# Shared-weight norm from TensorE products of each block with itself, standard form of the first similarities on two engines, x of batch 0 loaded first

### What is the reference?

```python
# graph attention over ctx: B=4, N=512, 128 features, 4 heads
sim = einsum('bhnd,bhmd->bnm', Q, K) / (sqrt(d) * H)
threshold = top_k(sim, int(n * 0.3))[0][:, :, -1:]
A = sigmoid(sim) * (sim >= threshold)
A = (A + swapaxes(A, -1, -2)) * 0.5
x = x + (1 - gamma) * layernorm(x) + gamma * A
# mixture of experts on z = layernorm(x): 8 experts of width 352, 2 per token
shared = silu(z @ sw1) * (z @ sw3) @ sw2          # width 704
x = x + routed(z) + shared
```

### Which lines change?

The load of ctx for batch 0 is now followed by the x tiles of batch 0, and sw1 and sw3 come after these. The transfer queue no longer waits for the squares before it loads experts. The squares of sw1 and sw3 are no longer made by ScalarE: TensorE multiplies each of 44 blocks of 128 columns with itself and adds all in one PSUM bank, and VectorE sums the diagonal. ScalarE keeps the gate's squares. Two of the four similarity tiles of batch 0 are put in standard form by VectorE, two by ScalarE. The statistics of the last x tile, the diagonal, the total and the scale move to later halvings, and GpSimd makes `blend(0)` ahead of `norm(0)`.

```diff
--- before.py
+++ after.py
@@ -241,6 +241,9 @@
         EZ, EH, EHT, EY = 0, 1, 5, 6
 
         W2_JUNK = 3
+
+        GRAM = 5
+        KEEP_DVE, KEEP_ACT = (0, 1), (2, 3)
         W2_SQUARED = {5: (0, 1), 6: (2, 3, 4), 7: (5,), 8: (6, 7)}
 
         EXP_TOP, EXP_BACK = 204 << 23, 50 << 23
@@ -313,8 +316,7 @@
             sp.dma_start(gam[:, 0:1], gamma[:].broadcast_to([P, 1])).then_inc(sm("gamma_in"), 16)
 
             def load_batch(b):
-                if b == 0:
-                    sp.dma_start(c_in, ctxt[b].rearrange("(t p) d -> p t d", p=P)).then_inc(sm(f"ctx_in{b % 2}"), 16)
+                if b == 1:
                     for a, w in enumerate((sw1, sw3)):
                         by_chunk = w.rearrange("(k p) i -> p k i", p=P)
                         sp.dma_start(sw13_in[:, :, a * FULL:(a + 1) * FULL], by_chunk[:, :, 0:FULL]).then_inc(sm("sw13_in"), 16)
@@ -324,13 +326,13 @@
                         sp.wait_ge(sm(f"res_out{t}"), 16 * (b - 1))
                     sp.dma_start(x1[b % 2][:, t, :], x[b, t * P:(t + 1) * P]).then_inc(sm(f"x_in{b % 2}"), 16)
 
+            sp.dma_start(c_in, ctxt[0].rearrange("(t p) d -> p t d", p=P)).then_inc(sm("ctx_in0"), 16)
             load_batch(0)
             load_batch(1)
             sp.wait_ge(sm("w_turned"), 1)
             full = FS // P
             sp.dma_start(sw2_sb[:, 0:full, :], sw2[0:full * P].rearrange("(c p) n -> p c n", p=P)).then_inc(sm("sw2_in"), 16)
             sp.dma_start(sw2_sb[0:FS - full * P, full, :], sw2[full * P:FS]).then_inc(sm("sw2_in"), 16)
-            sp.wait_ge(sm("squared"), 3)
 
             def load_expert(n):
                 g = LOADED[n]
@@ -478,9 +480,9 @@
             for b in range(B + 1):
                 if b < B:
                     standard(b)
+                    blend(b)
                     if b == 0:
                         norm(0)
-                    blend(b)
                 if b == 2:
                     norm(1)
                 for step_at in range(STEPS):
@@ -573,7 +575,7 @@
                 act.copy(gT, bank(ctx_bank(b) + 1)).then_inc(sm("g_done"), 1)
 
             def keep_sims(b):
-                for t in range(NT):
+                for t in range(NT) if b else KEEP_ACT:
                     act.wait_ge(sm("sim_made"), NT * b + t + 1)
                     if b:
                         act.wait_ge(sm("masked"), NT * b)
@@ -609,21 +611,15 @@
                         act.wait_ge(sm("s_up"), SC * (b - 1))
                     act.copy(zT[b % 2][:, 0, k, :], bank(k)).then_inc(sm("zT_high"), 1)
 
-            def square_shared():
-                act.wait_ge(sm("sw13_in"), 64)
-                for a in range(2):
-
-                    act.activation(w13_sb[:, (2 + a) * KC * FS:(3 + a) * KC * FS], w13_sb[:, a * KC * FS:(a + 1) * KC * FS], ACT.Square,
-                                   accum_out=wsq[:, a:a + 1]).then_inc(sm("squared"), 1)
-                act.activation(w13_sb[:, 4 * KC * FS:4 * KC * FS + KC * E], gwT[:].rearrange("p k e -> p (k e)"), ACT.Square,
-                               accum_out=wsq[:, 2:3]).then_inc(sm("squared"), 1)
+            def square_gate():
+                act.activation(A[:, 0, 0:KC * E], gwT[:].rearrange("p k e -> p (k e)"), ACT.Square, accum_out=wsq[:, 1:2]).then_inc(sm("squared"), 1)
 
             def square_expert(n):
                 g = LOADED[n]
                 act.wait_ge(sm(f"w13_in{n % 4}"), 16 * (n // 4 + 1))
                 act.wait_ge(sm("sw_low"), lows(SC - 1))
                 if n:
-                    act.wait_ge(sm("squared"), 3 + n)
+                    act.wait_ge(sm("squared"), 1 + n)
                 act.activation(w13_in[:, 0], w13_in[:, g + 1], ACT.Square, accum_out=wsq[:, 3 + g:4 + g]).then_inc(sm("squared"), 1)
 
             def square_w2(e):
@@ -666,7 +662,8 @@
 
             keep_ctx(0)
             keep_g(0)
-            square_shared()
+            act.wait_ge(sm("w_ev"), 2)
+            square_gate()
             keep_sims(0)
             for i in range(HALVINGS):
                 count(0, i)
@@ -804,11 +801,25 @@
             link(dve.tensor_scalar(gam[:, 2:3], gam[:, 1:2], -0.5, 0.5, ALU.mult, ALU.add))
             dve.tensor_scalar(gam[:, 3:4], gam[:, 1:2], 0.125, 0.125, ALU.mult, ALU.add).then_inc(sm("gamma_made"), 1)
 
-            def stats1(b):
+            def stats1(b, tiles=range(NT)):
                 dve.wait_ge(sm(f"x_in{b % 2}"), 16 * NT * (b // 2 + 1))
-                for t in range(NT):
+                for t in tiles:
                     link(dve.bn_stats(st1[:, t, :], x1[b % 2][:, t, :]))
                     dve.bn_aggr(mv1[:, t, :], st1[:, t, :]).then_inc(sm("stats1"), 1)
+
+            def keep_first():
+
+                dve.wait_ge(sm("standard_set"), 1)
+                for t in KEEP_DVE:
+                    dve.wait_ge(sm("sim_made"), t + 1)
+                    dve.tensor_scalar(S[:, t, :], bank(t), sc3[:, RS, t:t + 1], sc3[:, BIAS, t:t + 1], ALU.mult, ALU.add).then_inc(sm("sim_done"), 1)
+
+            def square_shared():
+
+                dve.wait_ge(sm("gram_made"), 1)
+                dve.wait_ge(sm("squared"), 1)
+                link(dve.tensor_tensor(A[:, 1, 0:P], bank(GRAM)[:, 0:P], ident[:], ALU.mult))
+                link(dve.tensor_reduce(wsq[:, 0:1], A[:, 1, 0:P], AX.X, ALU.add))
 
             def sim_stats(b):
                 for t in range(NT):
@@ -936,8 +947,8 @@
 
             def sum_squares(which):
                 if which < 2:
-                    parts = wsq[:, 3:3 + 2 * E] if which else wsq[:, 0:3]
-                    dve.wait_ge(sm("squared"), (0, 3)[which] + parts.shape[1])
+                    parts = wsq[:, 3:3 + 2 * E] if which else wsq[:, 0:2]
+                    dve.wait_ge(sm("squared"), 1 + (2 * E if which else 0))
                 else:
                     parts = w2sq[:].rearrange("p e c -> p (e c)")
                     dve.wait_ge(sm("w2_squared"), E * FC)
@@ -1159,14 +1170,19 @@
                                   ALU.subtract).then_inc(sm("zgT_done"), 1)
 
             sim_stats(0)
-            stats1(0)
+            stats1(0, range(NT - 1))
+            keep_first()
             start_halving(0)
-            sum_squares(0)
             for i in range(HALVINGS):
                 halve(0, i)
                 if i == 0:
+                    stats1(0, range(NT - 1, NT))
+                if i == HALVINGS - 3:
+                    square_shared()
+                    sum_squares(0)
+                if i == HALVINGS - 2:
                     keep_total(0)
-                if i == HALVINGS // 2:
+                if i == HALVINGS - 1:
                     scale(0)
             pick(0)
             flag_missed(0)
@@ -1414,9 +1430,15 @@
             make_g(0)
             warm(4)
             similar(0)
+            pe.wait_ge(sm("sw13_in"), 64)
+            blocks = 2 * KC * FS // P
+            for i in range(blocks):
+                block_of = w13_sb[:, i * P:(i + 1) * P]
+                ins = pe.matmul(bank(GRAM)[:, 0:P], block_of, block_of, start=(i == 0), stop=(i == blocks - 1))
+            ins.then_inc(sm("gram_made"), 1)
+            turn_ctx(1)
             pe.wait_ge(sm("consts_made"), 1)
             total_squares(0, bank(7)[:, 0:1])
-            turn_ctx(1)
             make_g(1)
             for n in range(1, NT + 1):
                 pe.wait_ge(sm("under_end"), n)
```

### Where does the old version spend its time?

How to read it: one execution, slowest core, us unless ns; L and a number is a source line. 1 busy time by engine, 2 the same in 40 slices (tenths; PEclk the granted TensorE clock), 3 DMA queues, 4 the chain that set the end, 5 groups by cost and what they waited for, 6 DMA issues and landing times.

```text
span 601.1 us, 10435 instructions
## 1 busy us (share of the span) xinstructions
PE 531.2 (88%) x2915; PEld 299.2 (50%) x2916; DVE 459.3 (76%) x1067; ACT 322.3 (54%) x552; POOL 257.2 (43%) x333
## 2 busy tenths in 40 slices
PE   7138998979999989989897899999999999999970
PEld 4027543434435434444453566666666666666630
DVE  2698789867888888879995478878778787787860
ACT  2872266993662566254466455555555555655530
POOL 3432340506052625210203236666767667675532
PEclk9559999999999999999988899999999999999985
DMA  7992103042001400060193224545445444454432
GB/s 253 368 396 82 71 19 120 25 139 90 1 1 58 153 0 2 17 219 1 49 242 105 70 55 74 89 82 81 79 86 89 84 77 82 87 86 88 57 49 35
DMA packets 32558, 56.49 MB, mean 94 GB/s; under 512 B 3720, under 2 KB 14216, under 8 KB 32528
## 3 DMA queue, kind: packets, MB, share of 16 engines
q0 software_dynamic: 8736, 20.45, 19.8%
q1 hardware_dynamic: 22208, 34.89, 17.1%
q10 hardware_dynamic: 1584, 0.79, 0.5%
HBM read 37.24 MB, written 18.87 MB: 93 GB/s over the span
## 4 chain that ended last, share of the span: by engine, by line
PE 60%; DVE 17%; ACT 10%; issue 5%; DMA 3%; POOL 2%; SPq 1%; POOLq 0%; ACTq 0%; DVEq 0%
PE ps L1493 24%; PE ps L1511 12%; PE ps L1397 9%; PE ps L1382 5%; ACT w_sb L627 3%; PE ps L1409 3%; PE ps L1387 3%; DVE junk L828 2%; PE ps L1502 2%; DMA out<-room,ridx 2%; DMA w_sb<-in_L_ffn_sw 2%; DVE w_sb L976 1%; DVE arena L982 1%; DVE arena L996 1%; ACT room L581 1%
## 5 line engine op out<-in xcount | busy, mean ns | idle before, releaser
L1493 PE MATMUL ps<-w_sb,room 128*128 x936 | 148.0, 315 | 4.3 <-DVE room L1158 4.3
L1493 PEld LDWEIGHTS ps<-w_sb,room 128*128 128x128 f16 x936 | 91.7, 98 | 59.3 <-issue 5.2
L1397 PE MATMUL ps<-sw_sb,arena 128*128 128x512 f32 x192 | 91.8, 618 | 3.4 <-DVE arena L996 3.4
L533 POOL DMA_INDIRECT out<-room,ridx x39 | 63.6, 1630 | 67.5 <-issue 22.1
L745 ACT ACTIVATE sw_sb<-arena,scl 128x1536 f16 x39 | 61.5, 1576 | 56.3 <-issue 45.3
L520 POOL DMA_INDIRECT room<-z_rows,gidx x39 | 71.3, 1829 | 41.6 <-POOL gidx L514 29.0
L1511 PE MATMUL ps<-sw_sb,room 128*128 128x512 f16 (+1 forms) x351 | 83.7, 385 | 1.4 <-DVE sw_sb L1153 1.4
L1382 PE MATMUL ps<-arena 128*128 128x512 f16 x352 | 79.9, 379 | 3.8 <-DVE arena L996 3.8
L1153 DVE SCALAR_TENSOR_TENSOR sw_sb<-arena,scl,sw_sb 128x1536 f16<-128x1536 f16 x39 | 71.4, 1830 | 0.4 <-issue 0.2
L1270 DVE SCALAR_TENSOR_TENSOR room<-ps,scl,room 128x352 f32<-128x352 f32 x39 | 22.8, 583 | 54.5 <-PE ps L1502 28.1
L1397 PEld LDWEIGHTS ps<-sw_sb,arena 128*128 128x128 f32 x192 | 34.2, 193 | 54.0 <-issue 49.9
(11 more groups left out here) (214 smaller groups left out, 841.8 us busy)
## 6 DMA issues: line engine op xcount, KB each, us to landing
w_sb<-in_L_ffn_w SPq DMA_DIRECT2D x16, 704.0 KB, 7.3
out<-arena SPq DMA_DIRECT2D x17, 256.0 KB, 2.1
arena<-in_x SPq DMA_DIRECT2D x16, 256.0 KB, 6.7
z_rows<-room SPq DMA_DIRECT2D x4, 1024.0 KB, 5.5
arena<-in_L_ffn_w SPq DMA_DIRECT2D x8, 512.0 KB, 6.5
w_sb<-in_L_ffn_sw SPq DMA_DIRECT2D x2, 1280.0 KB, 8.1
arena<-in_L_ffn_w SPq DMA_DIRECT2D x8, 192.0 KB, 7.6
sw_sb<-in_L_ffn_sw SPq DMA_DIRECT2D x1, 1280.0 KB, 11.6
```

The costliest lines, as they stand in the source:

```text
L533: gp.indirect_dma_start(out=out[:], out_offset=bass.IndirectOffsetOnAxis(ap=ridx[par][:], axis=0), in_=ysb[par], in_offset=None, compute_o ...
L1397: ins = pe.matmul(bank(HG0 + t), hgs[0:m, c, t * P:(t + 1) * P], sw2_sb[0:m, c, :], start=(c == 0), stop=(c == SC - 1))
L1493: ins = pe.matmul(bank(EH + 2 * par + a)[:, 0:FI], zgT[par][:, hz, k, :], w13_v[:, bass.ds(e + E * a, 1), k, hw, :].rearrange("p a i -> p ...
```

### How fast was the old version?

| what | value |
|---|---|
| median time | 604.06 us |
| the profiled execution: time, span | 602.86 us, 601.1 us |
| PE busy | 531.2 us (88%) |
| DVE busy | 459.3 us (76%) |
| ACT busy | 322.3 us (54%) |
| chain that ended last, by engine | PE 60%, DVE 17%, ACT 10%, issue 5%, DMA 3% |
| DMA queue q1 | 34.89 MB in 22208 packets |

### What did the forecast say?

Batch 0's chain of waits in the first 40 us was taken as the bound: counting 4.2 us earlier, 2.7 us left after additions between halvings, less 0.3 us of waiting, 2.4 us gained. Forecast 601.7 us, between 600.4 and 604.4.

### What happened to the run time?

The kernel needs nearly the same time, 0.41% less.

| | before | after |
|---|---|---|
| median time (22 runs each) | 604.21 us | 601.86 us |
| ratio, 95% interval | | 0.9959 (0.9941 to 0.9976) |
| span of the profiled execution | 601.1 us | 598.9 us |
| counting begins | 23.16 us | 19.63 us |
| threshold of batch 0 known | 40.05 us | 37.77 us |

By the ratio the kernel became 2.5 us faster (0.41% of 604.2 us; by the interval 1.5 to 3.6 us); the two medians lie 2.35 us apart. The two traces differ by 2.3 us from the threshold of batch 0 on, and this difference stays within 0.05 us at every later mark of the table, to the experts. So in these traces the gain is made in the first 40 us.

A forecast was written before the change was run, and what follows sets the result against it.

The forecast's parts named there:

- chain of waits: First 40 us: nothing runs beside the attention of batch 0, so its waits set the end and what follows shifts.
- the additions between the halvings: Batch 0, between halvings: the last tile's statistics, about 0.85 us, and the diagonal with its sum, about 0.6 us, come back.
- the allowed wait of 0.3 us: VectorE asking for TensorE's block products after five halvings, near 31 us: 0.3 us of waiting allowed, leaving 2.4 us gained.
- the squares on ScalarE hold up the similarities: Before the first count: ScalarE squares from 14.87 us, starts similarities at 20.16 us, though scale and bias were there at 17.36 us.
- x has to land first: Loads of batch 0: x lands first, so VectorE takes three tiles' statistics before 17.36 us.
- the halving of the four tiles between two engines: Similarities of batch 0: VectorE and ScalarE need two tiles each, half of 2.76 us on ScalarE.
- Counting was said to start near 18.9 us: First count of batch 0: starts near 18.9 us instead of 23.16 us, 4.2 us earlier.
- The products were said to end near 30.5 us: TensorE's block products: 17 passes at 0.24 us, 71 more in 8.5 us, ending just before VectorE asks near 31 us.
- The price of a pass: TensorE's block products: 0.12 us a pass at full clock, from twenty passes of 78 columns in 2.40 us.
- The way to slower: TensorE stays at 1.2 GHz, products end near 38.5 us, VectorE stands 7 us, time 608.5 us; slower overall had chance 0.18.

### Why was the prediction right, and which of its terms were mis-sized?

The cause of the gain is that the first count of batch 0 begins 3.5 us earlier (19.63 us against 23.16), and that 2.3 us of this are left when the threshold is known (37.77 us against 40.05). In the kernel before, ScalarE squared two weight matrices from 14.87 us on, 5.1 us of work, and so applied scale and bias of the similarities only at 20.16 us, 2.8 us after they were ready at 17.36 us. With only that work moved to TensorE, 1.2 us of the 2.3 are gained; the other 1.1 us come from loading x first and dividing the four similarity tiles between two engines, with the last x tile's statistics put between the halvings; neither of the two gains anything without the other. All that follows moves forward: the same 2.3 us stand between the traces at 60, 130, 255 and 330 us. The prediction had 2.4 us and 601.7 us; 601.86 us were measured. Its chain of waits was right. That the sums agree so well is in part luck: counting began 0.7 us later than forecast, while the additions between the halvings cost 0.2 us less and the allowed wait of 0.3 us did not occur.

Point by point:

- That the squares on ScalarE hold up the similarities was right. With the products on TensorE, but the loads, the four tiles and the statistics of x as before, ScalarE applied scale and bias from 18.00 us, where it had begun at 20.16 us, and the threshold came 1.2 us earlier, at 38.84 us instead of 40.05.
- That x has to land first for the rest was right, and so was the halving of the four tiles between two engines, but neither has a worth of its own. With the order of the loads put back the threshold came at 39.98 us, with all four tiles on ScalarE at 39.00 us, neither earlier than with the products alone, at 38.84 us; with both parts it came at 37.77 us. (The 0.16 us between 39.00 and 38.84 is no more than marks scatter from one execution to another.) Where the last x tile's statistics stand between the halvings, 18.0 to 18.15 us pass from the first count to the threshold, with the products alone 17.57 us; so this move, which no run tried by itself, can pay only where the count begins that much earlier. With x first and the squares left on ScalarE the count began 3.0 us later than before.
- Counting was said to start near 18.9 us, 4.2 us earlier; it was 19.63 us. About 0.5 us of that is not of the change: in this execution the six preparatory products ahead of the first transpositions took 1.46 us where they had taken 1.10 us before, and the similarities came 0.5 us later. With the block products made twice, a kernel with the same instructions and loads up to there, the six took 0.97 us and counting began at 19.01 us. The other 0.2 us is a term that was too small: from the bias to the first count 1.8 us passed in both executions, where the forecast had 1.5 us. It took half of ScalarE's 2.76 us for the two tiles of either engine; VectorE's two took 1.53 us, and 0.20 us of waiting followed.
- What comes back between the halvings was said to be 1.45 us. It was 1.25 us: from the first count to the threshold 18.14 us instead of 16.89. The last tile's statistics took 0.8 us and the diagonal with its sums 0.7 us, 1.5 us as forecast. But VectorE's small steps that ran beside GpSimd's blending of x were stretched by 0.4 us less than before: one step took 0.50 us instead of 0.17, where before two took 0.61 and 0.53 instead of 0.16. The 0.1 us between this sum and the 1.25 us is not accounted for. The Trainium skill says, in GPSIMD Engine Reference, section Key points, that GpSimd shares its SBUF interfaces with VectorE, with contention for VectorE instructions that run in a 2-port mode or have two SBUF inputs. The trace agrees so far that in all seven kernels these steps are long, up to the threshold, only while GpSimd has 128x512 tiles in work. The two long steps before combine two tiles; the long one of the changed kernel reads only one, and its mode is not shown.
- The products were said to end near 30.5 us, with 0.24 us a pass at the lower clock and 0.12 us at the higher, and 0.3 us of waiting was allowed. (From 17.6 us these terms add up to 30.2 us.) They ended at 29.28 us, 88 passes in 11.72 us, and there was no wait, as VectorE asked at 31.67 us. The granted clock averaged 0.68 from 17.6 to 23 us, which is about 3.5 us at 1.2 GHz and not 4. So the wait of 0.3 us is a term that was mis-sized. The stretch at the lower clock is not fixed: with the products made twice the clock was 0.50 in all of these 5.4 us, and 0.98 in the next 7 (176 passes took 22.51 us, 2.3 us more than twice the 10.09 us at full clock). An estimate from this: even with so long a stretch the 88 passes would have ended near 30.2 us, before VectorE asked for them. The price of a pass was borrowed from passes of 78 columns, with no reason given why 128 columns should take no longer. It held: with only the squares moved to TensorE, 88 passes of 128 columns took 10.09 us at a granted clock of 1.00, 0.115 us each. The Trainium skill counts four passes through the array for true fp32 (FP8 and Floating Point Precision, section TensorE Precision Notes). The trace agrees for wide products: each fp32 product stands in it as two records (the "passes" above), and those of 512 columns in the similarities follow one another every 0.43 us at a granted clock of 1.00, which at 2.4 GHz are 1032 cycles, twice 512. For 78 columns the same working gives 288 cycles, well over twice 78.
- The way to slower, a wait for the products, was a real one. With the products made twice they ended at 40.28 us, VectorE stood for 8.65 us and the kernel took 610.69 us, 6.0 us more than before. The changed kernel stays 2.4 us clear of it.

What stays open: whether the rest of the 2.5 us measured, 0.2 us over the marks of the traces, is more than scatter (the changed kernel's trace has one of the slowest starts of the seven, so other executions may gain more; no run shows it); and why one execution has a dip of the clock behind 120 us and another has none. The whole times of the partial kernels are too scattered to rank them, and the ranking above rests on the first 40 us of one trace each. The changed kernel, the one with only the squares moved and the one with four tiles on ScalarE all had the same slow start, 1.46 us for the six products, so that scatter does not make the difference between these three.

### What carries over to other kernels?

When one engine holds up a chain with work that nobody needs yet, moving that work to an idle engine gains only up to the next bound, here the landing of x and then one engine's share of the tiles; look for the next two bounds in the same trace and move them in the same change. Test each part with the others left in: here x first loses 3.0 us as long as the squares stay, and the split of the tiles, with the last tile's statistics put between the halvings, loses 1.1 us as long as x comes late (39.98 us to the threshold against 38.84). And where the moved work ends on a wait, put the wait behind work that has to be done anyway, and check the distance; here it was 2.4 us.

### What did the runs show of the hardware?

TensorE's pace at the start of the program differs from one execution to the next, with the same instructions and the same times of issue. The timeline of six preparatory products (256 columns, fp16) and of the transpositions of ctx in the changed kernel (start us, us, engine, line, operation, count):

```profile
5.84 1.46 PE L1317 MATMUL ps<-ident 128*128 128x256 f16 x6
7.09 0.78 PE L1336 MATMUL ps<-ident,room 128*128 128x128 f32 x4
```

and with the products made twice, unchanged up to there:

```profile
5.84 0.97 PE L1317 MATMUL ps<-ident 128*128 128x256 f16 x6
6.64 0.60 PE L1336 MATMUL ps<-ident,room 128*128 128x128 f32 x4
```

They took 1.46 and 0.97 us, and the transpositions behind them started 0.45 us apart; over the seven traces the six products took 0.97 to 1.46 us, while the windows give a granted clock of 1.00 for 5 to 10 us in all seven. Why the pace differs is not shown. On a chain that begins with such products this is half a microsecond of scatter in every mark that waits for them.

The block products were slower where TensorE had idled longer ahead of them. After 1.1 and 1.2 us without work (only the squares moved, and the changed kernel with the old order of the loads) the 88 records took 10.09 us, with a granted clock of 1.00 from 17.6 to 23 us. After 3.5 and 3.7 us (the changed kernel, and the same with four tiles on ScalarE) they took 11.72 us, with 0.68 in that stretch. After 4.4 us (products made twice) the clock was 0.50 there. In the changed kernel the lower clock cost TensorE 1.6 us against those 10.09 us, and the kernel nothing, as VectorE did not wait.

Fp32 records of 128 columns followed one another every 0.115 us at a granted clock of 1.00 (10.09 us for 88), although their weight loads lasted 0.19 us each on average and 9.90 us together. So the loads overlap the products and one another. Records of 78 columns took as long, 0.12 us.
